# Expert stage of a mixture-of-experts layer: the distances between its steps, five tiles in place of eight

**Trace summary.** One profiled execution on the slowest core, in us unless ns is written; L12 is line 12 of the kernel. 1 busy time (PEld: TensorE's weight loads), 2 busy tenths in 40 slices (PEclk: granted clock), 3 DMA queues, 4 the chain that ended last, 5 costly groups with the idle time before them and its releaser, 6 DMA issues.

```text
span 703.0 us, 21016 instructions
## 1 busy us (share of the span) xinstructions
PE 501.0 (71%) x6274; PEld 369.6 (53%) x6274; DVE 557.4 (79%) x2076; ACT 414.1 (59%) x1065; POOL 417.6 (59%) x459
## 2 busy tenths in 40 slices
PE   1677558689999999999866560887878888778000
PEld 1555424356677777667655550655655665556000
DVE  5767701566999999999999863899999999899295
ACT  1377745446665665565632421688788888777253
POOL 7188830211467777777766774367666766567354
PEclk9999959899999999999999955899999999999655
DMA  3033212222333333333311613233333333322697
GB/s 108 23 91 106 69 45 94 90 95 102 100 110 111 109 121 104 121 104 120 108 63 58 192 59 95 76 95 97 90 94 92 91 90 91 89 85 66 179 325 231
DMA packets 90723, 73.59 MB, mean 105 GB/s; under 512 B 9631, under 2 KB 77727, under 8 KB 90527
## 3 DMA queue, kind: packets, MB, share of 16 engines
q1 hardware_dynamic: 72223, 50.03, 24.1%
q0 software_dynamic: 8832, 17.93, 7.6%
q10 hardware_dynamic: 9600, 4.72, 2.3%
HBM read 36.57 MB, written 36.07 MB: 103 GB/s over the span
## 4 chain that ended last, share of the span: by engine, by line
DVE 49%; issue 16%; PE 11%; POOL 8%; DMA 7%; ACT 3%; DVEq 2%; ACTq 2%; SPq 1%; POOLq 0%
DVE bdt L1263 7%; DVE SS L1077 4%; DVE bdt L1254 4%; DVE bdt L1267 3%; POOL bdt L530 3%; POOL bdt L538 3%; PE ps L820 2%; DMA bdt<-ys_d 2%; DVE small L1085 2%; DVE bdt L1260 2%; DVE QVP L1095 2%; DVE small L1103 2%; DVE gc L1191 2%; DVE bdt L1262 2%; DVE uc L1195 2%
## 5 line engine op out<-in xcount | busy, mean ns | idle before, releaser
L577 POOL DMA_INDIRECT ys_d<-bdt x144 | 140.4, 975 | 82.8 <-issue 58.1
L560 POOL DMA_INDIRECT xs_d<-bdt,small x128 | 137.0, 1070 | 35.9 <-issue 35.0
L703 ACT ACTIVATE bdt<-QVP 128x424 f32 x144 | 80.2, 557 | 50.5 <-issue 47.4
L548 POOL TENSOR_TENSOR SS<-SS,small 128x512 f32<-128x512 f32 x32 | 32.9, 1048 | 94.7 <-DVE small L1081 94.7
L924 PE MATMUL ps<-bdt 128*128 128x192 f32 x288 | 77.0, 350 | 0.0
L928 PE MATMUL ps<-W,bdt 128*96 128x128 f32 x144 | 45.6, 317 | 41.1 <-DVE bdt L1270 38.5
L820 PE MATMUL ps<-Kb,QVP 32*32 32x128 f32 x2048 | 71.6, 278 | 0.0
L633 ACT ACTIVATE bdt<-ps 128x512 f32<-128x512 f32 x64 | 38.1, 597 | 49.2 <-PE ps L820 49.2
L820 PEld LDWEIGHTS ps<-Kb,QVP 32*32 32x32 f32 x2048 | 53.5, 107 | 16.3 <-issue 15.9
L933 PE MATMUL ps<-bdt 128*128 128x128 f32 x288 | 57.7, 282 | 0.0
L707 ACT ACTIVATE bdt<-bdt 128x96 f32<-128x96 f32 x144 | 51.8, 360 | 7.9 <-DVE bdt L1262 7.9
(11 more groups left out here) (210 smaller groups left out, 1340.6 us busy)
## 6 DMA issues: line engine op xcount, KB each, us to landing
bdt<-xs_d SPq DMA_DIRECT2D x144, 64.5 KB
bd_d<-bdt SPq DMA_DIRECT2D x16, 528.0 KB, 3.5
BD<-bd_d SPq DMA_DIRECT2D x32, 256.0 KB
bdt<-ys_d SPq DMA_DIRECT2D x32, 256.0 KB, 4.1
res_d<-bdt SPq DMA_DIRECT2D x32, 128.0 KB, 2.2
res<-res_d SPq DMA_DIRECT2D x16, 256.0 KB, 8.0
out<-bdt ACTq DMA_DIRECT2D x16, 256.0 KB, 3.9
ys_d<-bdt POOLq DMA_INDIRECT x144, 2.3
```

The lines of the kernel that those rows point to most:

```text
L560: pool.indirect_dma_start(out=xs_d, out_offset=bass.IndirectOffsetOnAxis(ap=sl32[s].bitcast(I32)[:, k * TILES + t:k * TILES + t + 1], axis=0),
L577: pool.indirect_dma_start(out=ys_d, out_offset=bass.IndirectOffsetOnAxis(ap=place[s].bitcast(I32), axis=0), in_=ye[s], in_offset=None).the ...
L703: act.activation(mine[s], table[:, bass.ds(c, TW)], ACT.Copy).then_inc(mine_ready, 1)
```

**Starting point.**

| what | value |
|---|---|
| time, median of 3 | 706.38 us |
| the profiled execution: time, span | 705.06 us, 703.0 us |
| mean granted TensorE clock over the span | 0.907 |
| VectorE, TensorE matmul, GpSimd, ScalarE busy, whole span | 79%, 71%, 59%, 59% |
| VectorE, TensorE matmul, ScalarE, GpSimd busy, 480 to 540 us | 56.82, 48.54, 48.04, 40.59 us of 60 |

**Computes.**

```python
logits = xf @ gate_w + gate_b                  # 16 experts, the 2 largest are kept
he = einsum('nd,edh->enh', xf, expert_w1) + expert_b1      # 128 -> 192
g  = clip(he[..., ::2],  -gate_clamp, gate_clamp)
u  = clip(he[..., 1::2], -up_clamp, up_clamp)
te = g * sigmoid(g * alpha) * gate_scale * (u + up_shift)  # 96 wide
oe = einsum('enh,ehd->end', te, expert_w2) + expert_b2     # 96 -> 128
y  = einsum('ne,end->nd', cw, oe)              # weights of the two
```

**Modification.** The distances of the expert stage's functions on three engines are set anew, and on VectorE the order of the first two functions of a step is turned round. No function changes; loads and scatters stay as they are.

```diff
-            staged(act, ETILES, [(y_copy, 8), (fetch, 0), (sigmoids, 3), (tet_copy, 6)], RING)
+            staged(act, ETILES, [(y_copy, 5), (fetch, 0), (sigmoids, 2), (tet_copy, 4)], RING)
...
-            staged(pe, ETILES, [(yt, 8), (tet, 6), (he, 2), (xet, 0)], RING)
+            staged(pe, ETILES, [(yt, 5), (tet, 4), (he, 1), (xet, 0)], RING)
...
-            staged(dve, ETILES, [(clip_e, 2), (xet_copy, 0), (gate_e, 4)], RING)
+            staged(dve, ETILES, [(xet_copy, 0), (clip_e, 1), (gate_e, 3)], RING)
```

**Outcome.** The kernel now needs 32.5% more time.

The changed kernel takes 936.04 us (median of 4 runs, 934.93 to 938.11), the kernel before 706.40 us. The ratio is 1.3251, with a 95% interval of 1.3216 to 1.3285. The profiled execution has a span of 933.2 us and a mean granted clock of 0.694, against 703.0 us and 0.907.

What follows compares the result with a forecast made beforehand. VectorE was taken to bound the expert stage at 1.44 us a tile; at 2.47 us, 143 tiles take 353 us in place of 206, pauses and drain about cancel: some 149 us more, 855 us, range 828 to 968 us.

Steps and rivals of the forecast that it cites:

- Where the time goes: Expert stage: VectorE and TensorE take turns, as VectorE's next step cannot start before `tet`, `he` and `xet` are done.
- The price of a turn at full clock: Expert stage: VectorE stands still 1.02 us a tile beside about 1.45 us of work, so a tile takes about 2.47 us.
- TensorE's clock: Expert stage: TensorE, busy 47% of 2.47 us a tile, was thought to hold granted clock 1.00, with a thin margin.
- the worse case: Expert stage at half clock: the chain from `tet` to the end of `xet` takes 0.8 us more, kernel about 970 us.
- The pauses and the drain: Expert stage: two pauses of the stage before partly hidden and a drain three tiles shorter, together about cancelling.
- The rival, that the near first product or VectorE's new order costs the time: Expert stage: follow-up runs' theory, not the prediction's; with both pairs opened, over 720 us; no chance given.

**Why the prediction was right in its direction and too low in its time.**

The main cause of the measured 936.04 us (before: 706.40 us): the change puts `tet` on TensorE one step behind VectorE's gate, where it stood two steps behind. TensorE emits `tet`, `he`, `xet` in this order, and VectorE's next step begins with the copy of what `xet` writes, so the two engines take turns. TensorE then stands idle once in every step, and its clock stays at 1.2 GHz; with three matmuls added to each step it rose to 2.4 GHz, and the kernel took 845.30 us. By that run, of the 229.7 us that the stage takes longer, the turns at full clock are 145.2 us and the lower clock 84.5 us. In the changed trace VectorE is idle ahead of each of the 144 copies, 1.66 us on average and 238.9 us in all. A second pair, `yt` one step behind ScalarE's `tet_copy`, hides behind the first: with the first alone put back the kernel still took 865.21 us. With both pairs put back at two steps, and the nearer first product, sigmoid, clip and gate and VectorE's new order kept, the kernel took 703.85 us.

- **Where the time goes: right.** The prediction said that VectorE, which bounded the stage with 56.82 us busy of 60, would stand still while TensorE does `tet`, `he` and `xet`. With the step from gate to `tet` shortened alone in the kernel before, it took 920.09 us. The prediction also named VectorE's new order, copy first, as part of the turn. It isn't needed: that kernel has the old order, and its VectorE waits 1.60 us for `he` in place of `xet`.
- **The price of a turn at full clock: right.** It was put at 1.02 us idle, 2.47 us a tile and 855 us for the kernel, worked out from one step of the trace of before. With three matmuls of no use added to each step, which kept the granted clock at 1.00, the changed kernel had 1.00 us, 2.45 us and 845.30 us. Of the 9.7 us between the two times, 4.8 are a stage that began earlier. The sum itself comes to 147 us more (353 - 206), where the prediction wrote 149.
- **The step that failed: TensorE's clock.** "I think it holds, but the margin is thin." It did not hold. The stage begins at the lower clock, as it did before (granted clock 0.50 from 440 to 444 us in both). Before, TensorE was busy in all of these 4 us, and the clock rose to 1.00 by 448 us. In the changed kernel it was busy for 3.06 us of them and for 10.16 us of the 16 up to 456 us, and the granted clock was 0.50 from there to the end of the stage. This costs 0.59 us a tile, 84.5 us of the 229.7. The prediction had put it at 0.8 us a tile and about 970 us for the kernel, as the worse case, and gave 968 us as the upper end of its range. The measured 936 us, 81 us above the 855 that it named, lie in the range only for that reason.
- **How it failed.** The prediction leaned on a stretch of 10 us ahead of the expert stage with 46% busy at a clock of 1.00 (350 to 360 us of the trace before). That stretch had come from full clock, and it did not keep it. It ends with 2 us without a matmul, and in the 4 us behind it the clock was 0.57 with TensorE busy for 3.88. The rows are of the kernel before: stretch and length, then the busy us of TensorE's matmuls, its weight loads, VectorE, ScalarE and GpSimd, then granted clock, DMA share and GB/s.

```profile
358.00:360.00 2.00, 0.00 (x0) 0.00 (x0) 1.86 (x19) 2.00 (x6) 1.62 (x2) 1.00 0.12 35
360.00:364.00 4.00, 3.88 (x17) 2.79 (x18) 3.90 (x6) 1.26 (x4) 1.04 (x2) 0.57 0.11 35
...
612.00:616.00 4.00, 1.97 (x14) 1.50 (x12) 1.54 (x8) 1.79 (x7) 2.58 (x3) 1.00 0.21 66
616.00:620.00 4.00, 3.04 (x12) 2.69 (x13) 3.54 (x16) 2.36 (x8) 2.50 (x4) 0.57 0.19 55
620.00:624.00 4.00, 3.49 (x25) 2.71 (x23) 3.79 (x18) 3.38 (x13) 2.84 (x3) 1.00 0.31 93
```

The expert stage of the kernel before shows the same: behind 4 us with 49% busy (612 to 616 us) the clock was 0.57, and then it rose again. So the trace before already spoke against counting on full clock with 47% busy. The expert stage, besides, starts from the low clock, and the question was what would raise it. With the step from gate to `tet` opened in the changed kernel and the one from `tet_copy` to `yt` left, the clock rose, two stretches of 4 us with 56 to 58% busy followed, and it fell to 0.50.

- **The pauses and the drain: nothing in sum, but by luck.** Two pauses of the stage before were to stay in part, and a drain three tiles shorter was to make up for them. Neither came. VectorE's clip waited 2.7 us for landed scatters before and not at all after, and from the last copy of turned rows to the last scatter it took 9.3 us before and 9.6 us after, since fewer steps took longer each.
- **What it overlooked.** The second pair, `tet_copy` and `yt`. It cost nothing in the changed kernel: with it alone put back to two steps the kernel took 935.60 us. But in the kernel before it alone gives 862.60 us, and with the first pair alone opened again the changed kernel still took 865.21 us.
- **The rival, that the near first product or VectorE's new order costs the time: fell.** Both are in the kernel that took 703.85 us. They add little even where there are turns: 936.04 us for the whole change against 920.09 us in one run for the step from gate to `tet` alone.

The Trainium skill, page "TensorE: Matmul & The Clock Gate", section "What's actually happening", says that the throttled clock is the default and that activity releases it. The traces agree: the only difference of work between the changed kernel at 0.50 and the one at 1.00 are matmuls whose result nobody reads.

The same page, section "Architectural detail", says that TensorE's queue can pull weight loads ahead of matmuls in flight, and that VectorE and ScalarE work strictly in order. The traces agree. In the changed kernel the weights of `xet` load at 702.29 us while `he` runs until 702.82. VectorE's clip needs only `he`, but it starts at 703.28, behind the copy that had to wait for `xet` and started at 703.07. ScalarE's `fetch` waits for no other engine, but with only the step from gate to `tet` opened it stood behind a `y_copy` that waited 0.88 us for `yt`. TensorE's matmuls kept their order as well: `he` didn't start ahead of the `tet` that waited until 701.52, although the copy that `he` needs had started at 700.01 and takes 0.29 us.

**What to carry to other kernels.**

In a software pipeline over in-order engines, count for every pair of functions how many steps lie between them on either side, and follow each loop of waits back to its start. Where a function waits for what another engine does late in the step just before, and holds up what that engine needs at the start of its next, the two take turns, however long the pipeline looks; a second step between them takes it away. Test such pairs one by one and then all together, for one can hide another. And when a change will leave TensorE idle part of the time, price its work at both clocks, begin with the clock that the stage starts at, and where a stretch of the trace is to show that the clock holds, read the stretch behind it too.

**What the runs showed of the hardware that was not expected.**

The granted clock stayed at 0.50 although TensorE, once the stage had settled, was idle for only about a microsecond at a time: in the changed kernel through the whole stage, with 62 to 65% busy and 1.1 us idle ahead of each `tet`, and with the step from gate to `tet` opened again for 344 us, with 80% busy and 0.50 us idle ahead of each `yt`. Adding three matmuls to each step made the changed kernel 90.7 us faster. The stage of the kernel before, from the same low start, was at 1.00 from 448 us on with 81% busy, fell to 0.57 once, behind the 4 us with 49% busy at 612 us, and was at 1.00 again from 620 us on, until the last tiles. So a busy share of 80% went with either clock.

`fetch` on ScalarE, whose source address comes from a register, stood behind 0.43 us in which ScalarE did nothing and waited for no engine ("issue"), nearly as long as its own 0.56 us. ScalarE's sequencer ("ACTq") was busy in it with the load of that register (L702), here in the kernel with the step from gate to `tet` opened:

```profile
L702 ACTq FUSED_REGOPS  x272: 51/152/157, 432.3 to 801.3; - x136
L702 ACTq TENSOR_LOAD <-bdt x144: 272/278/420, 432.0 to 801.0; - x144
```

The load takes 0.28 us and the work on the register 0.15 us. They lie on the 2.58 us round TensorE and ScalarE.
